# Causal mask placed by ScalarE copies instead of a TensorE matmul, with norms on GpSimd, block-wise batch change and gating at PSUM exit

## The edit

The bf16 mask matmul is gone. ScalarE copies a strip (zeros, then the triangle) into the last piece of the scores' banks (`P`), as soon as the exponent of tile t-2 has left them, and the scores' three matmuls of that piece accumulate onto it. Two matmuls at the start write the banks once (`b`). The rows of the second and third norm are normalised tile by tile on GpSimd (`y`) instead of VectorE (`Y`); the second batch's norm is turned in two blocks in two stages (`L 1 0`, `L 1 1`). Each head's attention output is gated by ScalarE in the copy that takes it out of PSUM, and the gating step `G` on VectorE is gone. The triangle is loaded ahead of the rotary tables.

```diff
 STAGE "ACT":
-T' 4 1; O'' 1; v 0; v 1; T' 5 0; X 0
-T' 5 1; h 3; T' 6 0; T' 6 1; X 1; T' 7 0; O' 0
-X 2; h+ 0; T' 7 1; X 3
-T 0 0; T 1 0; X 4; T 2 0; h+ 1
-T 3 0; X 5; X 6
-h+ 2; T 4 0; X 7
+T' 4 1; O'' 1; v 0; v 1; T' 5 0; X 0; P 2
+T' 5 1; h 3; T' 6 0; T' 6 1; X 1; P 3; T' 7 0; O' 0
+X 2; P 4; h+ 0; T' 7 1; X 3; P 5
+T 0 0; T 1 0; X 4; P 6; T 2 0; h+ 1
+T 3 0; X 5; P 7; X 6; P+ 0
+h+ 2; T 4 0; X 7; P+ 1
...
 START:
-... K 0; W 0; Y 0 0; ... Q+ 1; K 1; Q+ 2; ...
+... K 0; b; W 0; Y 0 0; ... Q+ 1; K 1; P+ 0; P+ 1; Q+ 2; ...
...
-    (0, 1, "ACT"): "X 1; h 2; X 2; h 3; W 3; X 3; T 0 0; T 1 0; X 4; v 0; v 1",
+    (0, 1, "ACT"): "X 1; P 3; h 2; X 2; h 3; W 3; X 3; P 4; P 5; T 0 0; T 1 0; X 4; P 6; v 0; v 1",
...
-    (4, 1): "Y 1 0", (4, 4): "Y 1 1",
-    (H - 2, 6): "T 4 1; v 2; v 3; L 1 0; L 1 1",
-    (H - 2, 6, "ACT"): "T 4 1; O' 1; v 2; v 3; L 1 0; L 1 1",
-    (H - 1, 1): "T' 5 1; Q+ 0",
-    (H + 2, 0): "G 0 0; G 0 1",
+    (4, 0): "y 1 0", (4, 2): "y 1 1", (4, 4): "y 1 2", (4, 6): "y 1 3",
+    (5, 1): "y 1 4", (5, 3): "y 1 5", (5, 5): "y 1 6", (5, 6): "y 1 7",
+    (H - 2, 2): "L 1 0",
+    (H - 1, 1): "L 1 1",
...
-    (H + 6, 1): "Y 2 0", (H + 6, 4): "Y 2 1",
+    (H + 6, 0): "y 2 0", (H + 6, 1): "y 2 1", (H + 6, 2): "y 2 2", (H + 6, 3): "y 2 3",
+    (H + 6, 4): "y 2 4", (H + 6, 5): "y 2 5; y 2 6",
+    (H + 7, 1): "y 2 7",
...
-T' 7 1; O' 0; ... A' 1 7; J 0 4; G 1 0
-s 1; s 2; s 3; s 4; O' 1; G 1 1; F 1 0; U 1; ...
+T' 7 1; O' 0; ... A' 1 7; J 0 4
+s 1; s 2; s 3; s 4; O' 1; F 1 0; U 1; ...
...
             sp.dma_start(ident[:], ident_in).then_inc(ident_loaded, 16)
+            sp.dma_start(mask[:, BLOCK - P:BLOCK], causal).then_inc(mask_loaded, 16)
             sp.dma_start(cos_sb, cos_t).then_inc(tables_loaded, 16)
             sp.dma_start(sin_sb, sin_t).then_inc(tables_loaded, 16)
-            sp.dma_start(causal_f, causal).then_inc(tables_loaded, 16)
...
+            def normalise_rows(i, t):              # GpSimd
+                b = i % B
+                if i == 1 and t == 0:
+                    pool.wait_ge(first_ready, CHUNKS)
+                if t % TPB == 0:
+                    wait_ring(pool, ring_done, ("L", i - 1, t // TPB))
+                pool.wait_ge(rstd_ready, NBLK + i)
+                ins = pool.tensor_scalar(normed[:, t, :], rows[:, b, t, :], mean[:, t:t + 1], rstd[:, t:t + 1],
+                                         ALU.subtract, ALU.mult)
+                if t % TPB == TPB - 1:
+                    ins.then_inc(normed_ready, 1)
...
             def constants():
                 act.wait_ge(ident_loaded, 16)
-                act.wait_ge(tables_loaded, 48)
-                act.copy(identb[:], ident[:])
                 act.activation(lexp[:, 0, 0:1], ident[:, 0:1], ACT.Exp)
-                act.copy(causalb[:], causal_f).then_inc(consts_ready, 1)
...
+            def put_mask(n, t):
+                _, pieces = score_cols(t)
+                dst, _, w = pieces[-1]
+                if (n, t) == (0, 0):
+                    act.wait_ge(mask_loaded, 16)
+                    act.wait_ge(pool_consts_ready, 1)
+                    act.wait_ge(banks_marked, 1)
+                elif (n, t) == (0, TPB):
+                    act.wait_ge(wvo_ready, 2)
+                if TILES * n + t >= 2:
+                    act.wait_ge(exp_ready, TILES * n + t - 1)
+                act.copy(score_pair(t)[:, dst:dst + w], mask[:, BLOCK - w:BLOCK]).then_inc(masked, 1)
...
             def take_out(n, k):
...
-                act.copy(to, ps[:, OUT_BANK, :]).then_inc(outT_taken, 1)
+                if n == 0 and k == 0:
+                    act.wait_ge(mod_steps, 8)
+                act.activation(to, ps[:, OUT_BANK, :], ACT.Copy,
+                               scale=mod_all[:, GATE, n // H:n // H + 1]).then_inc(outT_taken, 1)
...
-            def gate_attention(b, k):
-                part = attnT[:, b, cols_of(k)]
-                dve.wait_ge(outT_added, added(H * b + H - 1, k))
-                dve.tensor_scalar(part, part, mod_all[:, GATE, b:b + 1], None, ALU.mult).then_inc(attn_gated, 1)
...
             def scores(n, t):
                 at, pieces = score_cols(t)
-                if (n, t) == (0, 0):
-                    pe.wait_ge(consts_ready, 1)
-                elif (n, t) == (0, TPB):
-                    pe.wait_ge(wvo_ready, 2)
-                if TILES * n + t >= 2:
-                    pe.wait_ge(exp_ready, TILES * n + t - 1)
+                wait_tile(pe, masked, n, t)
...
                 for i, (dst, src, w) in enumerate(pieces):
-                    product(pair[:, dst:dst + w], q_hl[n % 2], k_hl[n % 2], lambda a: a[:, P * t:P * (t + 1)],
-                            lambda a: a[:, src:src + w], last=(i < len(pieces) - 1))
-                end = at + (t + 1) * P
-                pe.matmul(pair[:, end - P:end], identb[:], causalb[:], start=False, stop=True).then_inc(scores_filled, 1)
+                    ins = product(pair[:, dst:dst + w], q_hl[n % 2], k_hl[n % 2], lambda a: a[:, P * t:P * (t + 1)],
+                                  lambda a: a[:, src:src + w], first=(i < len(pieces) - 1), onto=(i == len(pieces) - 1))
+                ins.then_inc(scores_filled, 1)
+
+            def mark_banks():
+                pe.wait_ge(x_loaded[0], 16)
+                for bank in (0, 2):
+                    ins = pe.matmul(ps[:, bank, :], ident[:], rows[:, 0, 0:TPB, :], start=True, stop=True)
+                ins.then_inc(banks_marked, 1)
```

More of the change, by code:

```diff
@@ L28 @@
 SHIFT, SCALE, GATE = 0, 1, 2
-HEAD_STEPS = "SXINTAOQahl"
+HEAD_STEPS = "SXINTAOQahlP"
 STAGE = {
@@ L73 @@
 START = """
-M 0 0; Z 0 0; r 0 0; M 0 1; Z 0 1; r 0 1; K 0; W 0; Y 0 0; Y 0 1; L 0 0; L 0 1; Q+ 0; Q+ 1; K 1; Q+ 2; W 2; a+ 0; a+ 1
+M 0 0; Z 0 0; r 0 0; M 0 1; Z 0 1; r 0 1; K 0; b; W 0; Y 0 0; Y 0 1; L 0 0; L 0 1; Q+ 0; Q+ 1; K 1; P+ 0; P+ 1; Q+ 2; W 2; a+ 0; a+ 1
 h+ 0; l+ 0; h+ 1; l+ 1; Q+ 3; W 1; K 5
@@ L103 @@
 T' 4 1; I' 6; N' 6; I' 7; E 0; T' 5 0; N' 7; J 0 0; J 0 1; A' 0 0; T' 5 1; T' 6 0; T' 6 1; A' 0 1; T' 7 0; A' 0 2; A' 0 3
-T' 7 1; O' 0; J 0 2; U 0; J 0 3; A' 1 0; A' 1 1; A' 1 2; A' 1 3; A' 1 4; A' 1 5; A' 1 6; A' 1 7; J 0 4; G 1 0
-s 1; s 2; s 3; s 4; O' 1; G 1 1; F 1 0; U 1; H 0; F 1 1; M 3 0; M 3 1; C 1; Z 3; r 3
+T' 7 1; O' 0; J 0 2; U 0; J 0 3; A' 1 0; A' 1 1; A' 1 2; A' 1 3; A' 1 4; A' 1 5; A' 1 6; A' 1 7; J 0 4
+s 1; s 2; s 3; s 4; O' 1; F 1 0; U 1; H 0; F 1 1; M 3 0; M 3 1; C 1; Z 3; r 3
 """
@@ L216, in build @@
         ident = sb("ident", [P, P])
-        identb = sb("identb", [P, P], BF16)
-        causalb = sb("causalb", [P, P], BF16)
+        mask = sb("mask", [P, BLOCK])
         c_sb = sb("c_sb", [P, B])
@@ L274, in build @@
         st_mod = attnT[:, 0, 0:6 * M].rearrange("p (k d) -> p k d", d=M)
-        causal_f = attnT[:, 1, 0:P]
         st_ffn = tables[:].rearrange("p a t -> p (a t)")
@@ L317, in build @@
         pool_consts_ready = sem("pool_consts_ready")
-        consts_ready = sem("consts_ready")
+        mask_loaded = sem("mask_loaded")
+        banks_marked = sem("banks_marked")
+        masked = sem("masked")
         c_ready = sem("c_ready")
@@ L353, in build @@
         outT_added = sem("outT_added")
-        attn_gated = sem("attn_gated")
         route_steps = sem("route_steps")
@@ L497, in _ @@
             pool.memset(minus_half[:], -0.5)
+            pool.memset(mask[:, 0:BLOCK - P], 0.0)
             for e in range(E):
@@ L565, in _ @@
                     rstd_step(*of)
+                elif name == "y":
+                    normalise_rows(*of)
                 elif name == "s":
@@ L681, in _ @@
                     exponent(*of)
+                elif name == "P":
+                    put_mask(*of)
                 elif name == "T":
@@ L771, in mean_and_variance @@
                 dve.wait_ge(halves_ready, count)
+                if i >= 2:
+                    dve.wait_ge(normed_ready, NBLK * i)
                 dve.tensor_scalar(mean[:, some], mean_sum[:, some], 0.5, None, ALU.mult)
@@ L789, in rope_products @@
                 if g == 0:
-                    dve.wait_ge(tables_loaded, 48)
+                    dve.wait_ge(tables_loaded, 32)
                 if CHUNKS <= g < CHUNKS + SLOTS:
@@ L957, in _ @@
                     normalise_rows(*of)
-                elif name == "G":
-                    gate_attention(*of)
                 elif name == "F":
@@ L987, in _, with product @@
             pe.wait_ge(ident_loaded, 16)
-            def product(dst, left, right, lcols, rcols, first=True, last=True):
+            def product(dst, left, right, lcols, rcols, first=True, last=True, onto=False):
                 ins = None
                 for k, (a, c) in enumerate(((0, 0), (0, 1), (1, 0))):
-                    ins = pe.matmul(dst, lcols(left[a]), rcols(right[c]), start=first and k == 0, stop=last and k == 2)
+                    ins = pe.matmul(dst, lcols(left[a]), rcols(right[c]), start=first and k == 0, stop=last and k == 2,
+                                skip_group_check=onto)
```

(7 more changed lines are left out.)

## What the kernel has to compute

```python
mod = (silu(c) @ wmod).reshape(2, 6, 1, -1)      # sa, ca, ga, sb, cb, gb
h = layernorm(x) * (1 + ca) + sa
q, k = rope(h @ w_q), rope(h @ w_k); v = h @ w_v  # per head
s = q @ k.T / 128
s = s - 1e30 * (i < j)                           # causal mask
x = x + ga * (softmax(s) @ v @ w_o)
h = layernorm(x) * (1 + cb) + sb
x = x + gb * ffn(h)
```

## The kernel as it stood

| | before |
|---|---|
| time, median of 3 runs | 472.37 us (470.63 to 472.39) |
| profiled execution: its time, its span | 472.37 us, 470.5 us |
| mean granted TensorE clock, share of full speed | 0.978 |
| PE busy (share of the span) | 433.6 us (92%) |
| DVE busy | 382.6 us (81%) |
| POOL busy | 306.1 us (65%) |
| ACT busy | 300.6 us (64%) |

### Profiler output for the unedited kernel

How to read it: one execution, slowest core, us unless ns; L and a number is a source line. 1 busy time by engine, 2 the same in 40 slices (tenths; PEclk the granted TensorE clock), 3 DMA queues, 4 the chain that set the end, 5 groups by cost and what they waited for, 6 DMA issues and landing times.

```text
span 470.5 us, 7674 instructions
## 1 busy us (share of the span) xinstructions
PE 433.6 (92%) x2608; PEld 366.6 (78%) x2608; DVE 382.6 (81%) x840; ACT 300.6 (64%) x655; POOL 306.1 (65%) x314
## 2 busy tenths in 40 slices
PE   2659899999989999999999999999998999899995
PEld 2548788898869888788888888888886878677883
DVE  5877888898998886888788878898899567698874
ACT  3544767586757677767676767767585685356542
POOL 3315776889878796789886778888887634430310
PEclk9967999999999999999999999999998999999999
DMA  8612121212211211122212112121211300000001
GB/s 285 184 23 68 46 47 45 49 44 66 47 44 46 47 45 46 40 52 47 62 37 59 46 46 47 45 46 45 46 46 46 107 0 1 0 2 20 5 23 45
DMA packets 16390, 24.03 MB, mean 51 GB/s; under 512 B 2528, under 2 KB 7136, under 8 KB 16352
## 3 DMA queue, kind: packets, MB, share of 16 engines
q1 hardware_dynamic: 15456, 21.96, 18.7%
q0 software_dynamic: 320, 1.05, 0.6%
q10 hardware_dynamic: 576, 0.53, 0.5%
HBM read 5.71 MB, written 1.05 MB: 14 GB/s over the span
## 4 chain that ended last, share of the span: by engine, by line
PE 72%; DVE 14%; POOL 4%; ACT 4%; DMA 3%; issue 1%; SPq 0%; DVEq 0%; ACTq 0%
PE ps L992 57%; PE ps L1004 14%; DVE normed L782 2%; DMA swapped<-sin_part 2%; PE ps L1074 2%; POOL probs L532 1%; DVE neg_max L815 1%; POOL turned L521 1%; ACT probs L631 1%; DVE probs L910 1%; DVE turned L805 1%; ACT hT L611 1%; DVE probs L917 1%; DVE sin_part L798 1%; DVE stats L760 1%
## 5 line engine op out<-in xcount | busy, mean ns | idle before, releaser
L532 POOL TENSOR_SCALAR probs<-probs,inv_sum 128x128 f32<-128x128 f32 (+7 forms) x128 | 95.7, 749 | 75.2 <-DVE inv_sum L820 74.6
L631 ACT ACTIVATE probs<-ps,neg_max 128x128 f32<-128x128 f32 (+7 forms) x128 | 95.5, 746 | 56.0 <-DVE neg_max L815 55.8
L644 ACT CAST probsT_hi<-ps 128x512 fp32r<-128x512 f32 (+1 forms) x192 | 90.3, 480 | 45.0 <-PE ps L1004 43.4
L815 DVE TENSOR_REDUCE neg_max<-ps 128x1 f32<-128x128 f32 (+7 forms) x128 | 95.7, 747 | 21.5 <-PE ps L1074 21.1
L834 DVE TENSOR_TENSOR probsT_lo<-ps,probsT_hi 128x512 fp32r<-128x512 f32 (+1 forms) x192 | 102.5, 547 | 11.9 <-ACT probsT_hi L644 11.5
L1004 PE MATMUL ps<-ident,probs 128*128 128x128 f32 x592 | 95.5, 275 | 4.2 <-POOL probs L532 2.2
L521 POOL TENSOR_TENSOR turned<-turned,swapped 128x512 f32<-128x512 f32 x60 | 77.5, 1291 | 9.6 <-DMA swapped<-sin_part 9.5
L992 PE MATMUL ps<-k_hi,q_hi 128*128 128x128 f32 (+2 forms) x192 | 75.4, 393 | 8.6 <-DVE k_lo L809 4.9
L1004 PEld LDWEIGHTS ps<-ident,probs 128*128 128x128 f32 x592 | 70.6, 141 | 15.7 <-DVE probsT_lo L834 3.0
L992 PE MATMUL ps<-k_hi,q_lo 128*128 128x128 f32 (+2 forms) x192 | 66.8, 348 | 0.0
L992 PE MATMUL ps<-k_lo,q_hi 128*128 128x128 f32 (+2 forms) x192 | 66.5, 346 | 0.0
(11 more groups left out here) (148 smaller groups left out, 909.5 us busy)
## 6 DMA issues: line engine op xcount, KB each, us to landing
swapped<-sin_part SPq DMA_DIRECT2D x124, 128.0 KB, 2.3
out_dram<-rows SPq DMA_DIRECT2D x4, 256.0 KB, 2.3
probs<-in_w_qk SPq DMA_DIRECT2D x1, 896.0 KB, 12.0
tables<-in_w_gate_up SPq DMA_DIRECT2D x1, 640.0 KB, 3.7
rows<-in_x SPq DMA_DIRECT2D x2, 256.0 KB, 3.5
tables<-in_cos_t SPq DMA_DIRECT2D x1, 512.0 KB, 6.7
tables<-in_sin_t SPq DMA_DIRECT2D x1, 512.0 KB, 7.6
probs<-in_w_vT POOLq DMA_DIRECT2D x1, 512.0 KB, 9.2
```

Source lines behind the costliest of these rows:

```text
L532: pool.tensor_scalar(probs[:, t % 4, 0:w], probs[:, t % 4, 0:w], inv_sum[:, t:t + 1], 1.0, ALU.mult, ALU.mult).then_inc(probs_ready, 1)
L631: act.activation(probs[:, t % 4, 0:w], score_pair(t)[:, at:at + w], ACT.Exp, bias=neg_max[:, t:t + 1], accum_out=row_sum[:, t:t + 1]).then ...
L644: act.copy(probsT[t // TPB][0][:, j0:j0 + k, P * (t % TPB):P * (t % TPB + 1)], bank_of(unit)[:, 0:k * P].rearrange("p (j i) -> p j i", i=P ...
L815: dve.tensor_reduce(neg_max[:, t:t + 1], score_pair(t)[:, at:at + (t + 1) * P], AX.X, ALU.max, negate=True).then_inc(max_ready, 1)
```

## Timing with the edit

The edit saved 2.8% of the run time.

| | before | after |
|---|---|---|
| time, median | 472.38 us (4 runs) | 458.83 us (458.25 to 459.19, 4 runs) |
| ratio, 95% interval | 1 | 0.9719 (0.9693 to 0.9745) |
| profiled execution: time, span | 472.37, 470.5 us | 458.81, 457.0 us |
| mean granted TensorE clock | 0.978 | 0.975 |

The account below looks back on a forecast made before the run. The prediction took TensorE to bound the kernel where the change acts. Mask matmul 10.9, plus blocks and gating 2.5, less 2.5 for copies' delays, gave 10.9 us off 472.37: about 461.5 us, range 453 to 469.

Parts of the forecast that it names:

- The mask matmul holds a slot of 0.04 us, and makes the next weights 0.09 us late: On TensorE behind each tile's scores: 0.13 us saved before an fp32r product, 0.04 before transposes; 0.68 a head, 10.9 in all.
- ScalarE's copies fit into 1.37 us of slack: On ScalarE, 128 mask copies of 0.4 us on average fit between exponent and scores two tiles on; delayed casts cost 2.5 us.
- The norms moved to GpSimd come early enough to be free: The norms moved to GpSimd were claimed to come early enough to cost nothing; no term in the sum.
- Blocks at the batch change and gating at PSUM's exit take 2.5 of 3.8 us: TensorE's waits, 1.5 us for split rows at the batch change and 2.3 for gated outputs at the end, shrink by 2.5.
- The rival: Copies ahead of ScalarE's casts hold TensorE up 0.2 us each: 25.6 us against 13.4 saved, 484.6 us; slower by over 0.5%: 0.09.

## Looking back

### Why the prediction was right in its time, and which steps of it failed

The forecast was 461.5 us, the time 458.83 us: 10.9 us off were forecast, 13.5 came. Direction and size held, but partly because errors cancelled: the norms gained 5.6 us where nothing was forecast, and the copies cost more than forecast. The gain has three causes, none of them most of it: the mask matmul's time on TensorE, less what the copies cost; VectorE's norms that GpSimd's operations held up; the batch change and the gating. Putting one part back at a time cost 5.5 us (mask), 5.6 us (norms) and 2.4 us (batch blocks and gating) by the spans of the profiled executions; the sum is the 13.5 us by which the spans differ. By medians, each on its own chip, the three cost 5.8, 6.7 and 2.8 us, 15.3 in all, so that the spans add up so exactly is chance, and a price is good to about 1 us.

- **The mask matmul holds a slot of 0.04 us, and makes the next weights 0.09 us late: 10.9 us over 16 heads.** Right. An undisturbed head fell from 21.99 to 21.20 us, 0.79 us where 0.68 was forecast; ahead of transposes the mask's slot was 0.06 to 0.07 us, not the 0.04 that was taken. With both the matmul and the copies in place the kernel took 467.04 us, 8.8 us more by ratio and 10.2 us by its profile, nearly all in heads 1 to 13; in the first and the last two heads it made less than 0.4 us either way. The busy time of 0.23 us would have promised 29.9 us for the 128 matmuls.
- **ScalarE's copies fit into 1.37 us of slack; 2.5 us for what they delay.** The slack was there in the steady heads; the 2.5 us, charged for delayed casts, were too small, and they fall at the start and the end. In the middle heads the copies cost nothing: 21.99 us with the matmul alone and with matmul and copies. Over the whole kernel they cost 3.0 us by the medians of these two kernels, 4.7 us by their profiles. The term of the sum took the slack of a steady head for all heads. In the first head the copies stand in line with ScalarE's other start-up work (24.28 us without, 27.60 us with them), and TensorE ran part of it at half clock, as it did in four of the six kernels with copies and in neither without them; behind the start of the last head they cost 1.2 us more. Which order would spare the first head is open: moving two of the copies gave 457.02 us, not clear of the spread.
- **The norms moved to GpSimd come early enough to be free.** This step failed. It asked only what the norms cost on GpSimd and not what VectorE paid for them. They cost little there: in one head GpSimd is busy throughout and TensorE waits 0.96 us for it, and with the norms on VectorE in a form that GpSimd does not hold up that head is 0.38 us shorter. With the plain norms back on VectorE the kernel took 464.87 us, 6.7 us more on its chip and 5.6 by its profile. There the rows show a group of four tiles at 3.50 us, against 1.11 us beside an idle GpSimd, ending after the GpSimd operations beside it, and TensorE waiting 2.31 us for the VectorE work behind. With the same norms on VectorE at the same places, in a form that also writes its accumulator, the group took 1.39 us and the kernel 459.02 us. So what the move to GpSimd gained was to be rid of the hold-up of VectorE by GpSimd, not of VectorE's work of some 0.33 us a tile.
- The Trainium skill ("SBUF — State Buffer", Who interferes with whom) says that a VectorE tensor_scalar that does not write its accumulator can take the port pair shared with GpSimd, and that whoever issues second is blocked for the whole instruction. The runs agree: 3.50 against 1.39 us for the two forms.
- **Blocks at the batch change and gating at PSUM's exit take 2.5 of 3.8 us.** The size came out, the reading behind it did not, so this was in part luck. With both undone the kernel took 461.16 us, 2.8 us more on its chip and 2.4 by its profile: 1.5 us in the head of the batch change, 1.4 us at the end, and a start 1.2 us shorter. But of the 3.8 us of waits, taken as 1.5 for split rows at the batch change and 2.3 for gated outputs at the end, 1.28 stood in the first norm, at 12.43 us, and the changed kernel still waits 1.8 us for split rows at its start and 1.8 us for the gated output. At the batch change the waits of the two heads are 0.9 us in all with the blocks apart and 1.7 us with them in one place, so what made the rest of that 1.5 us is not shown. At the end the waits fell by 0.5 us (0.39 and 1.95 with the gate on VectorE, 1.81 without), and TensorE was spared a stretch at a mean granted clock of 0.57, 3.96 us long, where the changed kernel has 1.00.
- The rival, copies that hold TensorE up by 0.2 us each (484.6 us), did not come: TensorE's matmuls waited for copies 5 times, 6.3 us in all, and 3.6 of these in a place where the kernel before had waited 3.46 us for something else.

In numbers, forecast and measured by the spans: matmul 10.9 and 10.2, blocks and gate 2.5 and 2.4, copies -2.5 and -4.7, norms 0 and 5.6.

### What to carry to other kernels

Price a TensorE instruction by the distance between starts, the late weights behind it included. When work leaves an engine, look also at how long it really took there and at what ran beside it: four equal VectorE tiles took 1.11 us beside an idle GpSimd and 3.50 us beside a busy one. Slack read in the steady part doesn't hold at the start and at the end, so charge a new step there by itself. And see at what time a wait stands before you charge it to a stage: a sum over the whole kernel doesn't tell.

### What the runs showed of the hardware

- One wait costs more than its length when the clock falls behind it. In the kernel before, a wait of 1.96 us was followed by 3.13 us at half clock, so the head lost about 3.6 us; after a wait of 1.70 us in an earlier head the clock stayed at full speed. With the norms back on VectorE a wait of 2.3 us was followed by half clock in one head and not in another. At the end, waits of 1.94 and 1.95 us in the two kernels that gate on VectorE were followed by half clock, and waits of about 1.8 us in the six others were not. What decides is not shown.
- The same seems to meet a VectorE tensor_tensor with both inputs in SBUF; only one place shows it, and no run varied it. In the kernel before, VectorE's second rotary addition stands beside a long GpSimd subtraction that ran from 18.50 to 22.99 us; it took 3.70 us, and the same form took 0.69 us begun at 18.48, just ahead of the subtraction, and 0.68 us later:

```profile
19.84 3.70 DVE L805 TENSOR_TENSOR turned<-turned,swapped 128x512 f32<-128x512 f32 x1 [0.67 <-DMA swapped<-sin_part]
...
26.31 0.68 DVE L805 TENSOR_TENSOR headT<-headT,attnT 128x512 f32<-128x512 f32 x1
```

- On GpSimd a 128x128 tensor_scalar took 0.37 us with one per-partition scalar and a constant and 0.79 us with two per-partition scalars (the changed kernel):

```profile
27.59 0.37 POOL L534 TENSOR_SCALAR probs<-probs,inv_sum 128x128 f32<-128x128 f32 x1 [4.71 <-DVE inv_sum L855]
...
119.08 0.79 POOL L544 TENSOR_SCALAR normed<-rows,mean,rstd 128x128 f32<-128x128 f32 x1
```
